# ELU as a maximum of two terms, and one weight chunk split on GpSimd, in a two-layer graph network kernel

### Which function is being tuned?

```python
def rgat_conv(x, W, q, k, b, src, dst, etype, heads, out_ch, n_nodes):
    xr = jnp.einsum('nd,rdf->rnf', x, W)
    oi = xr[etype, dst]
    oj = xr[etype, src]
    alpha = jax.nn.leaky_relu(oi @ q + oj @ k, NEG_SLOPE)
    m = jax.ops.segment_max(alpha, dst, num_segments=n_nodes)
    e = jnp.exp(alpha - m[dst])
    z = jax.ops.segment_sum(e, dst, num_segments=n_nodes)
    a = e / (z[dst] + EPS)
    msg = (a[:, :, None] * oj.reshape(-1, heads, out_ch)).reshape(-1, heads * out_ch)
    return jax.ops.segment_sum(msg, dst, num_segments=n_nodes) + b

h = rgat_conv(xn, W1, q1, k1, b1, src, dst, edge_type, 4, 192, n)   # layer 1, four heads
h = jax.nn.elu(h)
out = rgat_conv(h, W2, q2, k2, b2, src, dst, edge_type, 1, 768, n)  # layer 2, one head
x = x + out + linear_attention(xn)
x = x + int8_feed_forward(layernorm(x))
```

### What was edited?

ScalarE's third pass of a tail, Relu of `he_m` into `he`, is removed; VectorE's last operation takes the larger of exp(min(m, 0)) - 1 and m, and reads `he_m` in place of `he`. The four remaining steps of the tails of heads 0 to 2 are laid at other places of the loop. GpSimd makes `w_hi` and `w_lo` of the first chunk of layer 2, where ScalarE made the one and VectorE the other. GpSimd's subtract waits until the tail is written; ScalarE's `w_hi` of the second chunk waits for GpSimd's subtract.

```diff
@@ GpSimd
             pool.wait_ge(mm_done, H * R * NB + 2)
             pool.memset(xt_hi[:, :, ND:NPAD], 0.0)
             pool.memset(xt_lo[:, :, ND:NPAD], 0.0).then_inc(pad_done, 1)
+            pool.wait_ge(w_in[C_2 % 2], 16 * loads_to(C_2))
+            weights_free(pool, C_2 - 2)
+            pool.tensor_copy(w_hi[C_2 % 2][:, :, :], wst[C_2 % 2][:, :, :]).then_inc(w_hi_done, 1)
+            pool.wait_ge(hf_done, 2 * H)
+            pool.wait_ge(w_hi_done, C_2 + 1)
+            pool.tensor_tensor(w_lo[C_2 % 2][:, :, :], wst[C_2 % 2][:, :, :], w_hi[C_2 % 2][:, :, :], ALU.subtract).then_inc(w_lo_done, 1)
@@ ScalarE
-                b0, b1 = PARTS[step // 3]
-                if step % 3 == 0:
-                    act.wait_ge(hm_step, 2 * h + step // 3 + 1)
+                b0, b1 = PARTS[step // 2]
+                if step % 2 == 0:
+                    act.wait_ge(hm_step, 2 * h + step // 2 + 1)
                     if h >= 1:
                         act.wait_ge(hf_done, 2 * h)
                     act.activation(he_e[0:DB, b0:b1, :], he_m[0:DB, b0:b1, :], ACT.Relu, scale=-1.0).then_inc(hx_step, 1)
-                elif step % 3 == 1:
-                    act.wait_ge(hx_step, 6 * h + step)
+                else:
+                    act.wait_ge(hx_step, 4 * h + step)
                     act.activation(he_e[0:DB, b0:b1, :], he_e[0:DB, b0:b1, :], ACT.Exp, scale=-1.0).then_inc(hx_step, 1)
-                else:
-                    act.activation(he[0:DB, b0:b1, 0:HD], he_m[0:DB, b0:b1, :], ACT.Relu).then_inc(hx_step, 1)
@@ ScalarE, in the loops of the heads
-                            if 2 <= 5 * (r - 1) + ss < 8:
-                                head_tail(h - 1, 5 * (r - 1) + ss - 2)
+                            if 3 <= 5 * (r - 1) + ss < 7:
+                                head_tail(h - 1, 5 * (r - 1) + ss - 3)
@@ ScalarE, between the layers
             ht_hi(0, 0, 4)
-            for step in range(6):
+            for step in range(4):
                 head_tail(H - 1, step)
             ht_hi(0, 4, NDB)
             ht_hi(1, 0, NDB)
-            w_hi_part(C_2)
             for g, (b0, b1) in enumerate(ROWS):
                 act.wait_ge(kr_done, len(ROWS) + g + 1)
...
             act.activation(kcol_leak[:, :, 0:R], kcol[:, :, R:2 * R], ACT.Copy, scale=0.2).then_inc(kl_done, 1)
+            act.wait_ge(w_lo_done, C_2 + 1)
             w_hi_part(C_2 + 1)
@@ VectorE
-                dve.wait_ge(hx_step, 6 * h + 3 * q + 3)
+                dve.wait_ge(hx_step, 4 * h + 2 * q + 2)
                 to = he_m[0:DB, b0:b1, :] if h < H - 1 else hn[1][0:DB, b0:b1, HD:CW]
-                last = dve.scalar_tensor_tensor(to, he_e[0:DB, b0:b1, :], -1.0, he[0:DB, b0:b1, 0:HD], ALU.add, ALU.add)
+                last = dve.scalar_tensor_tensor(to, he_e[0:DB, b0:b1, :], -1.0, he_m[0:DB, b0:b1, :], ALU.add, ALU.max)
@@ VectorE, between the layers
             ht_lo(1, 0, NDB)
-            w_lo_part(C_2)
             dve.wait_ge(kc_done, 2)
```

### What did one profiled run look like?

How to read it: one execution, slowest core, us unless ns; L and a number is a source line. 1 busy time by engine, 2 the same in 40 slices (tenths; PEclk the granted TensorE clock), 3 DMA queues, 4 the chain that set the end, 5 groups by cost and what they waited for, 6 DMA issues and landing times.

```text
span 1604.3 us, 34799 instructions
## 1 busy us (share of the span) xinstructions
PE 1542.1 (96%) x10294; PEld 1097.4 (68%) x10295; DVE 1246.6 (78%) x2642; ACT 816.3 (51%) x1079; POOL 207.5 (13%) x474
## 2 busy tenths in 40 slices
PE   6999999999999999999999999989999999999987
PEld 3555566785566666999999999965556555555554
DVE  7788879993899993788998989954873677777784
ACT  5432326643355652788888888752222333333352
POOL 4113112300000000000000000000000233333340
PEclk9999999999999999999999999989999999999998
DMA  5123215614575646500042312045665701011302
GB/s 197 44 71 107 73 38 161 211 47 143 180 226 187 205 136 178 158 33 33 32 120 75 106 56 81 15 124 154 204 190 183 259 0 59 0 59 58 115 17 97
DMA packets 127541, 177.75 MB, mean 111 GB/s; under 512 B 15802, under 2 KB 98979, under 8 KB 127450
## 3 DMA queue, kind: packets, MB, share of 16 engines
q1 hardware_dynamic: 127450, 176.62, 34.9%
HBM read 119.69 MB, written 56.89 MB: 110 GB/s over the span
## 4 chain that ended last, share of the span: by engine, by line
PE 75%; issue 15%; DVE 6%; ACT 1%; POOL 1%; DVEq 1%; DMA 1%; ACTq 0%; POOLq 0%
PE ps L2321 23%; PE ps L2275 15%; PE ps L2391 9%; PE ps L2390 9%; PE ps L2087 4%; PE ps L2061 2%; PE ps L2062 2%; PE ps L2063 2%; PE ps L2402 1%; DVE oh_q L1566 1%; DVE oh_p L1567 1%; PE ps L2258 1%; PE ps L2136 1%; PE ps L2213 1%; DMA fx<-y_d 1%
## 5 line engine op out<-in xcount | busy, mean ns | idle before, releaser
L2321 PE MATMUL ps<-xrh,pf 128*128 (+1 forms) x2360 | 392.5, 329 | 4.8 <-DVE pf L1837 4.8
L2321 PEld LDWEIGHTS ps<-xrh,pf 128*128 128x128 f32 x2360 | 386.0, 191 | 11.2 <-issue 8.7
L2061 PE MATMUL ps<-w_hi,xt_hi 128*128 128x384 f16 x600 | 196.7, 328 | 12.2 <-DVE w_lo L1577 5.2
L2390 PE MATMUL ps<-x,ph 128*128 (+1 forms) x600 | 195.2, 325 | 7.9 <-POOL pl L1036 7.8
L1837 DVE SCALAR_TENSOR_TENSOR pf<-vb,CT 128x1260 f32<-128x1260 f32 x118 | 172.9, 1468 | 33.6 <-PE ps L2321 33.6
L2391 PE MATMUL ps<-x,ph 128*128 (+1 forms) x600 | 196.7, 328 | 0.0
L2062 PE MATMUL ps<-w_lo,xt_hi 128*128 128x384 f16 x600 | 196.3, 327 | 0.0
L2063 PE MATMUL ps<-w_hi,xt_lo 128*128 128x384 f16 x600 | 196.2, 327 | 0.0
L1833 DVE SCALAR_TENSOR_TENSOR vb<-vb,tb 128x1260 f32<-128x1260 f32 x118 | 170.0, 1466 | 13.1 <-ACT vb L1311 12.2
L1745 DVE CUSTOM_DVE_ANT_0 tt_junk<-kbc,mb 126x1260 bf16<-126x1260 f32 x120 | 169.1, 1467 | 11.7 <-issue 11.7
L1311 ACT ACTIVATE vb<-qbc,kcol 128x1260 f32<-128x1260 f32 x118 | 158.3, 1345 | 37.7 <-DVE pf L1837 36.4
(11 more groups left out here) (283 smaller groups left out, 2477.8 us busy)
## 6 DMA issues: line engine op xcount, KB each, us to landing
qbc<-tq_d SPq DMA_DIRECT2D x12, 1260.0 KB, 6.3
wst<-in_L_gnn_W SPq DMA_DIRECT2D x60, 192.0 KB, 2.8
xr_d<-ev SPq DMA_DIRECT2D x60, 192.0 KB, 2.0
x_d<-ev SPq DMA_DIRECT2D x60, 192.0 KB, 2.3
mb_d<-mb SPq DMA_DIRECT2D x30, 310.1 KB
mb<-mb_d SPq DMA_DIRECT2D x30, 310.1 KB
xrh<-xr_d SPq DMA_DIRECT2D x3, 2880.0 KB, 15.6
x<-x_d SPq DMA_DIRECT2D x2, 3840.0 KB, 18.1
```

The costliest lines, as they stand in the source:

```text
L2061: pe.matmul(ps[:, bank, 0:CW], a_hi, hi[:, k, :], start=(k == 0), stop=False)
L2321: mm = pe.matmul(out[b], pf[j][:, b * DB:b * DB + P], x, start=(first and b % 2 == 0), stop=False, skip_group_check=True)
L2390: pe.matmul(ps[:, bank, 0:CW], p, cols(off, off + CW), start=start, stop=False, skip_group_check=True)
```

### What were the times without the change?

| | |
|---|---|
| time, median of 3 runs | 1605.05 us (1604.0 to 1606.74) |
| time of the profiled execution | 1605.95 us |
| its span in the profile | 1604.3 us |
| TensorE busy (matmul) | 1542.1 us, 96% |
| VectorE busy | 1246.6 us, 78% |
| ScalarE busy | 816.3 us, 51% |
| GpSimd busy | 207.5 us, 13% |
| mean granted TensorE clock | 0.987 of full speed |

### What was expected?

Between the layers TensorE mostly waits for VectorE and ScalarE; 1.7 (head 3's tail) + 0.5 (`kcol` copy) + 0.3 (clock) = 2.5 us gained, giving 1602.5 us, range 1601.0 to 1604.6.

### Did it help?

The kernel needs nearly the same time, 0.17% less.

The changed kernel takes 1602.7 us, median of 20 runs (1596.26 to 1606.52), beside 1604.67 us for the kernel before, median of 20 (1600.22 to 1609.25). The ratio is 0.9983, 95% interval 0.9975 to 0.9992: faster by 2.7 us, 1.3 to 4.0. The ratio is taken over the single runs; the two medians lie 1.97 us apart. Ratios leave out the few single runs that were far slower than the rest of their kernel (1642.62 us of the ELU part alone, 2280.68 and 6794.36 of the kernel before).

A forecast was written before the change was run, and what follows sets the result against it.

The forecast's parts named there:

- the shorter tail of head 3: Between the layers: with two passes less, VectorE's second write of head 3's tail starts at about 1055.1, 1.7 us earlier.
- The passes saved in heads 0 to 2: While the heads run, TensorE waits only 2.6 us in 370, so the Relu pass lost there on ScalarE buys nothing.
- The copy of the node columns to `kcol`: Behind the node columns: with `w_lo` off VectorE the copy follows the columns directly, another 0.5 us.
- the 0.3 us for the clock behind the columns: Transposes behind the `kcol` wait run at half clock; a shorter gap may spare part, an estimated 0.3 us on the mean.
- just in time: GpSimd's weight parts, started at 1058.2, end at 1067.3 to 1070.3; the first product wants them at about 1070.1.
- The strongest way to slower: GpSimd and VectorE hinder each other between the layers, `xt_lo` and GpSimd's pair stretch by half, product at 1076.3: 1608.7 us.

The follow-up runs named there:

- the ELU part alone: Changed kernel without GpSimd's block, first-chunk `w_hi` and `w_lo` back on ScalarE and VectorE; ratio 1.0002, run again 0.9991.
- GpSimd's part alone: Kernel before, with GpSimd making `w_hi` and `w_lo` of the first chunk and the ELU still in three passes; ratio 0.9999.

### Why was the prediction right, and where a step of it missed?

The forecast was 1602.5 us, 2.55 us less than the 1605.05 it started from. Measured were 1602.7 against 1604.67 us, a ratio of 0.9983 (0.9975 to 0.9992), 2.7 us less. The account of the stretch between the layers held but for one term. That nearly all of it reached the kernel's time was luck in part, as the last two paragraphs of this section show.

**The main cause is the shorter tail of head 3 between the layers.** There TensorE waits for a chain of ScalarE and VectorE. Without the two last Relu passes the second half of the ELU result is written 13.69 us after the start of head 3's last 40 matmuls, in place of 15.47, and all behind it comes 1.78 us earlier: the largest of the three parts of 2.66 us by which the stretch from those matmuls to layer 2's first product is shorter (28.51 us in place of 31.17). The forecast had 1.7 (by its own start of 1055.1 for the write it is 1.8). With the new ELU alone, and no work on GpSimd, the stretch was 29.01 us.

**The passes saved in heads 0 to 2 are worth nothing**, as forecast. With the new tail in these heads only, they took 397.16 us from their first product to the last 40 matmuls as before, TensorE's waits in them stayed at 2.6 us, the stretch behind them was 31.35 us, and the ratio was 1.0007 (0.999 to 1.0023).

**The copy of the node columns to `kcol` no longer stands behind `w_lo`, VectorE's low part of the first weight chunk.** The forecast gave 0.5 us for it; TensorE's wait fell from 0.81 to 0.31 us, and the copy came another 0.5 us earlier.

**The failed step is the 0.3 us for the clock behind the columns.** The forecast took it that a shorter wait for `kcol` would spare a part of TensorE's time at half clock, so that the ten transposes behind it ran faster. They took 2.30 us before and after. The shorter wait did not shorten the time at half clock: it was 3.4 us with a wait of 0.81 us (the kernel before) and 3.4 us with 0.31 us (the changed one). With GpSimd's part alone the transposes did take 1.94 us, but the fall only came later and the 3.4 us went on under the products behind them, which gave the 0.36 us back. What comes ahead of the fall is the 4.7 us of node columns, 180 matmuls of six columns each: in the kernel with the new ELU alone the clock fell before they had ended. With TensorE kept busy in the tail, two matmuls of 384 columns put ahead of each node column, and the wait still 0.31 us, the clock stayed at 2.4 GHz and the transposes took 1.26 us; without the wide matmuls it fell and they took 2.30. In the place of the failed term the clock gave 0.38 us where the forecast had not looked: in VectorE's row of 16 `xt_lo` (the low float16 parts of the result) behind the tail, 8.28 us in place of 8.66, as TensorE's time at 1.2 GHz there fell from 6.8 to 3.4 us. With 20 filler transposes in the tail the clock never fell there and the row took 7.42 us. The two errors, 0.3 too much and 0.38 too little, nearly cancel, which is why the sum of 2.5 us met the 2.66 of the trace.

**GpSimd was not "just in time" but 5.7 us early.** The forecast scaled a subtract of 252 elements (753 ns) to 6.9 us for 2304; it took 4.57 us, and the cast 2.10 us, just under the 2.2 to 5.2 given for it. The 753 ns are a mean; the median of those 150 subtracts is 666 ns and the longest takes 1054. In proportion the median gives 6.1 us. An estimate from 666 ns and 4.57 us is 1.90 ns an element and 0.19 us for the instruction itself, and a scaling in proportion multiplies the latter too. The GPSIMD Engine Reference of the Trainium skill, in its section "Elementwise — side-by-side cycle accounting", has 4497 ns for a tensor_tensor add of 2048 float32 elements; an estimate in proportion from that page is 5.1 us for 2304, and the trace's 4.57 us is what counts.

**The strongest way to slower, GpSimd and VectorE in each other's way, did not come.** With GpSimd's part alone each `xt_lo`, which reads PSUM and SBUF, took 544 ns, and 542 before; the row of 16 took 8.84 us, as it did in a kernel without GpSimd's part. The page SBUF — State Buffer of the Trainium skill (section "SBUF: two separate sides") has the two engines lock a shared port pair against each other when the VectorE operation reads two inputs from SBUF. The traces agree on both sides: `xt_lo` was not touched, but the cast that began 0.29 us into VectorE's last write of the tail, which reads `he_e` and `he` in SBUF and takes 0.96 us, took 2.63 us, and 2.10 where VectorE was at `xt_lo`.

**The parts do not add up, and that was not forecast.** The forecast took it that a shorter stretch is a shorter kernel. Measured to layer 2's first aggregation product, some 210 us on, the new ELU alone leaves 0.8 us of its 2.16, GpSimd's part alone none of its 0.68, and both together 2.5 of 2.66. With the new ELU alone the clock stays at 1.2 GHz for 6.8 us from the end of the columns, 3.4 us of them under layer 2's products; with GpSimd's part beside it for 3.4 us, 0.9 of them under the products. That gives back 1.2 us (184.5 against 183.3 us from the first product to that mark), in both executions profiled. At the aggregation's first product the new ELU alone then loses another 1.55 us: behind a wait of 2.84 us for GpSimd the clock is at 1.2 GHz for 3.4 us in both executions, and at 2.4 GHz behind the same wait in the kernel before and in the whole change. Another 256 us on, at 470 us, the new ELU alone is 0.8 us later than the kernel before, GpSimd's part alone 0.1 us later, and both together 2.5 us earlier. The times agree: ratios of 1.0002 and 0.9991 for the ELU alone, 0.9999 for GpSimd alone, 0.9983 for both.

So the part that is most of the gain brought no gain by itself, and the forecast would have named 2.2 us for it. Why the clock falls for longer, or once more, with the new ELU alone stays open: the kernel before has the same waits, 0.8 us behind its columns and 2.85 us ahead of the aggregation, with 3.4 us of low clock behind the one and none behind the other.

### What carries over to other kernels?

Where TensorE waits for a chain of ScalarE and VectorE, a pass taken off that chain shortens it by the pass's time from start to start (1.05 and 0.74 us for the two passes here, 1.78 us measured); the same pass under a busy TensorE is worth nothing. A shorter stretch is not yet a shorter kernel: measure again at marks further on. After a shift of a microsecond or two, look at the granted clock behind every later gap before summing parts: 3.4 us at half clock cost 1.55 to 1.7 us here where TensorE was busy, and that can take back what one part gained. Scale a short instruction's time in proportion only as an upper bound.

### What did the runs show of the hardware that was not expected?

The granted clock fell to 1.2 GHz while TensorE was recorded as fully busy: with the new ELU alone, from 1063 to 1064 us, all 1.00 us busy with matmuls of six columns, its mean was 0.82, and 0.50 from there on. The same stretch with wide matmuls between the narrow ones was at 1.00 throughout. The page TensorE: Matmul & The Clock Gate of the Trainium skill (section "What's actually happening") ties the clock to how busy TensorE has been of late; the tail, where it fell after an idle stretch, agrees, and at the node columns the busy time of the profile alone would not have told.

The low spans of this stretch came in two lengths only, about 3.4 and 6.8 us, in the seven traces that have them. The same wait need not bring one: all eight traces have TensorE wait 2.84 or 2.85 us ahead of the aggregation, and the clock was at half for 3.4 us behind it in three (the new ELU alone, twice, and the kernel with wide matmuls) and never in the other five. In three kernels whose timelines agree to 0.01 us up to there, the span in the tail began 14.6 us (the kernel before) and 15.5 us (the two others) after the 40 matmuls; the row of `xt_lo` took 8.66 us in the one and 8.84 in the two.

With TensorE kept busy in the tail the time was 1600.18 us, ratio 0.9975 (0.9959 to 0.9991): work that nobody reads, 2.31 us of it, made the stretch 0.85 us shorter than with the change alone.
